# Keys and values from one projection, two sets of key buffers, values turned by transposes

**Profile.** One profiled execution on the slowest core, in us unless ns is written; L12 is line 12 of the kernel. 1 busy time (PEld: TensorE's weight loads), 2 busy tenths in 40 slices (PEclk: granted clock), 3 DMA queues, 4 the chain that ended last, 5 costly groups with the idle time before them and its releaser, 6 DMA issues.

```text
span 411.5 us, 10277 instructions
## 1 busy us (share of the span) xinstructions
PE 386.1 (94%) x3500; PEld 347.8 (85%) x3500; DVE 290.7 (71%) x1036; ACT 284.8 (69%) x873; POOL 304.4 (74%) x417
## 2 busy tenths in 40 slices
PE   7587987989999999999999999999999999889996
PEld 7576875969899898989899888988898989768995
DVE  2857686677976789477976688477966685567654
ACT  3487696577884878477975879487966796477132
POOL 4299889478985799759976799569965898477243
PEclk9889996999999999999999999999999999989999
DMA  7572601000100110010000110011000010000000
GB/s 225 198 299 105 211 20 45 12 2 2 29 2 15 41 30 0 2 53 4 28 1 16 40 30 2 1 53 30 2 2 20 9 27 2 14 15 25 2 27 25
DMA packets 13058, 17.15 MB, mean 42 GB/s; under 512 B 2384, under 2 KB 11344, under 8 KB 12880
## 3 DMA queue, kind: packets, MB, share of 16 engines
q1 hardware_dynamic: 12432, 15.78, 11.8%
q10 hardware_dynamic: 576, 0.73, 0.5%
HBM read 14.41 MB, written 2.10 MB: 40 GB/s over the span
## 4 chain that ended last, share of the span: by engine, by line
PE 74%; POOL 11%; DVE 5%; issue 4%; ACT 2%; DMA 2%; POOLq 1%; SPq 0%; DVEq 0%
PE G_ps L1093 16%; PE G_ps L1095 14%; PE G_ps L1094 14%; PE S_ps L1190 11%; PE O_ps L1223 10%; PE T_ps L1205 8%; POOL score L476 4%; POOL score L515 3%; DMA wkv_raw<-in_wkv 2%; POOL bias L465 1%; POOL y_l L506 1%; PE G_ps L1113 1%; DVE score L927 1%; PE T_ps L1231 1%; ACT wq_h L682 1%
## 5 line engine op out<-in xcount | busy, mean ns | idle before, releaser
L644 ACT ACTIVATE score<-score,neg_max 128x129 f32<-128x129 f32 (+1 forms) x256 | 113.3, 447 | 10.8 <-DVE neg_max L927 10.1
L476 POOL TENSOR_TENSOR score<-maskrow,bias 128x386 f32<-128x386 f32 x128 | 119.0, 952 | 1.7
L927 DVE CUSTOM_DVE_ANT_0 score<-S_ps,score 128x129 f32<-128x129 f32 (+1 forms) x256 | 76.2, 353 | 40.2 <-PE S_ps L1190 40.0
L515 POOL TENSOR_SCALAR score<-score,rdenom 128x128 f32<-128x128 f32 (+1 forms) x128 | 68.2, 544 | 27.7 <-DVE rdenom L935 26.3
L653 ACT ACTIVATE score<-score,rdenom 128x128 f32<-128x128 f32 (+1 forms) x128 | 51.1, 448 | 29.0 <-DVE rdenom L935 29.0
L1205 PE MATMUL T_ps<-ident,score 128*128 128x128 f32 x384 | 54.2, 278 | 7.5 <-POOL score L515 7.4
L1205 PEld LDWEIGHTS T_ps<-ident,score 128*128 128x128 f32 x384 | 43.7, 143 | 10.1 <-issue 9.0
L1223 PE MATMUL O_ps<-pT,v_live 128*64 128x256 f32 (+1 forms) x512 | 51.3, 345 | 0.0
L644 ACT ACTIVATION_READ_ACCUMULATOR score<-score,neg_max 128x1 f32 x256 | 48.5, 190 | 0.0
L1190 PE MATMUL S_ps<-k_h,q_h 64*128 64x130 f32 (+1 forms) x256 | 43.0, 332 | 5.4 <-DVE neg_max L927 3.6
L1223 PEld LDWEIGHTS O_ps<-pT,v_live 128*64 128x64 f32 x512 | 33.0, 142 | 15.5 <-issue 5.5
(11 more groups left out here) (112 smaller groups left out, 1123.7 us busy)
## 6 DMA issues: line engine op xcount, KB each, us to landing
xs<-in_x SPq DMA_DIRECT2D x8, 256.0 KB, 2.9
scratch<-in_q SPq DMA_DIRECT2D x4, 512.0 KB, 3.3
scratch<-in_s SPq DMA_DIRECT2D x4, 512.0 KB, 5.2
scratch<-in_x SPq DMA_DIRECT2D x8, 256.0 KB, 2.7
out_rows<-out_sb SPq DMA_DIRECT2D x16, 128.0 KB, 1.7
bias<-in_bias_rows SPq DMA_DIRECT2D x1, 1544.0 KB, 7.9
scratch<-in_wo SPq DMA_DIRECT2D x2, 512.0 KB, 3.7
bias<-in_bias_rows SPq DMA_DIRECT2D x1, 772.0 KB, 9.8
```

The costliest lines, as they stand in the source:

```text
L476: g.tensor_tensor(score[:, h % RING, :], maskrow[:, :], bias[:, h, :], ALU.subtract).then_inc(score_bias, 1)
L515: i = g.tensor_scalar(score[:, s, c:c + w], score[:, s, c:c + w], rdenom[:, s, qt:qt + 1], 1.0, ALU.mult, ALU.mult)
L644: a.activation(score[:, s, c:c + w], score[:, s, c:c + w], ACT.Exp, bias=neg_max[:, s, qt:qt + 1], scale=-1.0, accum_out=denom[:, s, qt:qt ...
L927: v.tensor_tensor_reduce(out=score[:, s, c:c + w], in0=S_ps[i][:, s0:s0 + w], in1=score[:, s, c:c + w], scale=1.0, scalar=3.0e38, op0=ALU. ...
```

**Timings so far.**

| what | value |
|---|---|
| median of 3 runs | 417.13 us (412.66 to 417.38) |
| profiled execution, its own time | 413.3 us |
| profiled span | 411.5 us |
| TensorE matmuls busy | 386.1 us (94%) |
| VectorE, ScalarE, GpSimd busy | 290.7, 284.8, 304.4 us |
| granted TensorE clock, whole span | 0.979 |
| chain that ended last | TensorE 74%, GpSimd 11%, VectorE 5% |

**Task.**

```python
# B=8 batches of N=256 rows of DIM=256; H=16 heads of DH=64, which share ONE key and ONE value head
xn = layernorm(x, g_in)
q  = (xn @ Wq).reshape(b, n, 16, 64).transpose(0, 2, 1, 3) * 64**-0.5
kv = xn @ Wkv                          # 256 x 128: columns 0-63 keys, 64-127 values
k, v = kv[..., :64], kv[..., 64:]
k, v = [null_key; k], [null_value; v]  # 257 keys
sim  = q k^T + bias, causal and padding masks
out  = softmax(sim) @ v                # per head
a    = layernorm(out.reshape(b, n, 1024) @ Wo, g_out)
h    = layernorm(a) * gamma + beta
y    = silu(h @ w1 + b1)               # 1024 wide, w1 and w2 dequantised from integers
return x + a + 0.5 * (y @ w2 + b2)
```

**Modification.** One projection with all 128 columns of the weights replaces the two: keys land in partitions 0 to 63 and values in 64 to 127. ScalarE copies them to a buffer `kvT` with the null value taken off, and from there makes the keys' high part for both halves of the partitions; VectorE makes the low parts. In the transposes of pair 1, two more transposes turn `kvT` into rows, and ScalarE and VectorE each copy one half of the values from there to `v_live`. Keys have two sets of buffers, by the parity of the batch. In the steady timetable the job KV moves from step 7, side A, to step 2, side B, and the jobs after it take other banks; the special timetables of the first and the last batches stay. The weights of keys and values come in one transfer instead of two.

```diff
@@ -55,9 +55,9 @@
 
 STEADY = [
     (0, "A", "F1", 2, 2, 0), (0, "B", "Q", 3, 0, 1), (1, "A", "F1", 3, 2, 2), (1, "B", "X", 0, -1, 0),
-    (2, "A", "W", 0, 1, 1), (3, "A", "Q", 0, -1, 2), (3, "A", "W", 1, 1, 0), (3, "B", "F2", 0, 2, 1),
-    (4, "B", "Q", 1, -1, 2), (5, "A", "F2", 1, 2, 0), (5, "A", "HT", 0, 1, 1), (6, "A", "F1", 0, 1, 2),
-    (6, "B", "Q", 2, -1, 0), (7, "A", "KV", 0, -1, 1), (7, "A", "F1", 1, 1, 2)]
+    (2, "A", "W", 0, 1, 1), (2, "B", "KV", 0, -1, 2), (3, "A", "Q", 0, -1, 0), (3, "A", "W", 1, 1, 1),
+    (3, "B", "F2", 0, 2, 2), (4, "B", "Q", 1, -1, 0), (5, "A", "F2", 1, 2, 1), (5, "A", "HT", 0, 1, 2),
+    (6, "A", "F1", 0, 1, 0), (6, "B", "Q", 2, -1, 1), (7, "A", "F1", 1, 1, 2)]
 SPECIAL = {
 
     -1: [(0, "A", "X", 0, -1, 0), (0, "A", "KV", 0, -1, 1), (0, "A", "Q", 0, -1, 2)],
@@ -142,8 +142,7 @@
 
         wq_h, wq_l = sb("wq_h", [P, KD, INNER], F32R), sb("wq_l", [P, KD, INNER], F32R)
 
-        wkv_h, wkv_l = sb("wkv_h", [P, KD, 3 * DH], F32R), sb("wkv_l", [P, KD, 3 * DH], F32R)
-        wk_h, wk_l, wv_h, wv_l = (wkv_h[:, :, 0:P], wkv_l[:, :, 0:P], wkv_h[:, :, P:], wkv_l[:, :, P:])
+        wkv_h, wkv_l = sb("wkv_h", [P, KD, 2 * DH], F32R), sb("wkv_l", [P, KD, 2 * DH], F32R)
         wo_h, wo_l = sb("wo_h", [P, PAIRS, DIM], F32R), sb("wo_l", [P, PAIRS, DIM], F32R)
         w1_h, w1_l = sb("w1_h", [P, KD, F], F32R), sb("w1_l", [P, KD, F], F32R)
         w2_h, w2_l = sb("w2_h", [P, FM, DIM], F32R), sb("w2_l", [P, FM, DIM], F32R)
@@ -154,7 +153,8 @@
 
         q_h, q_l = sb("q_h", [P, PAIRS, N], F32R), sb("q_l", [P, PAIRS, N], F32R)
 
-        k_h, k_l = sb("k_h", [P, C1 + 1], F32R), sb("k_l", [P, C1 + 1], F32R)
+
+        k_h, k_l = sb("k_h", [P, 2, C1 + 1], F32R), sb("k_l", [P, 2, C1 + 1], F32R)
         o_h, o_l = sb("o_h", [P, PAIRS, N], F32R), sb("o_l", [P, PAIRS, N], F32R)
         y_h, y_l = sb("y_h", [P, FM, N], F32R), sb("y_l", [P, FM, N], F32R)
 
...
@@ -387,8 +388,7 @@
                 if isinstance(b, int) and b == -1:
                     load_x(0)
                     wkv_rows = wkv.rearrange("(a p) n -> p a n", p=P)
-                    sp.dma_start(wkv_raw[:, :, DH:], wkv_rows).then_inc(wkv_in, 16)
-                    sp.dma_start(wkv_raw[:, :, 0:DH], wkv_rows[:, :, 0:DH]).then_inc(wkv_in, 16)
+                    sp.dma_start(wkv_raw[:, :, :], wkv_rows).then_inc(wkv_in, 16)
                     load_queries(0)
                     load_bias(1)
                     load_queries(1)
...
@@ -612,10 +613,23 @@
                     a.activation(q_h[:, 2 * j:2 * j + 2, :], G_ps[bank][:, :].rearrange("p (a n) -> p a n", a=2),
                                  ACT.Copy, scale=Q_SCALE).then_inc(q_hi, 1)
                 elif kind == "KV":
-                    if not first:
-
-                        act.wait_ge(scores_done, H * c)
-                    a.activation(k_h[:, 1:C1], G_ps[bank][:, 0:N], ACT.Copy).then_inc(k_hi, 1)
+                    if first:
+                        act.wait_ge(kv_zero, 1)
+                        act.wait_ge(kv_biased, 1)
+                    else:
+
+                        act.wait_ge(trans_done, PAIRS * (c - 1) + 2)
+
+                        act.wait_ge(k_ready, c)
+                        if c > 1:
+
+                            act.wait_ge(scores_done, H * (c - 1))
+                    a.activation(kvT[:, :], G_ps[bank][:, 0:N], ACT.Identity,
+                                 bias=kv_bias[:, :]).then_inc(kvT_done, 1)
+                    act.wait_ge(kvT_done, c + 1)
+                    for r in (0, DH):
+                        i = a.activation(k_h[r:r + DH, c % 2, 1:C1], kvT[0:DH, :], ACT.Copy)
+                    i.then_inc(k_hi, 1)
 
             def hidden(j, c):
 
@@ -661,6 +675,11 @@
 
                     act.wait_ge(pv_done, COUPLES * b + p // 2 - 1)
                 a.activation(pT[:, 2 * (p % 4), :], T_ps[0][:, 0:N + P], ACT.Copy).then_inc(pT_even, 1)
+                if p == 1:
+
+                    if not (isinstance(b, int) and b == 0):
+                        act.wait_ge(pv_done, COUPLES * b)
+                    a.activation(v_live[:, 0, :], T_ps[0][:, N + P + DH:N + 2 * P], ACT.Copy).then_inc(v_ready, 1)
 
             def o_high(b, q):
 
@@ -706,10 +725,12 @@
                     a.activation(denom[:, 0, :], halves[:, :], ACT.Exp)
                     lo, hi = BIAS_HEADS[0]
                     act.dma_start(bias[:, lo:hi, :], bias_rows[:, lo:hi, :]).then_inc(bias_in[0], 16)
-                    act.dma_start(row_sb[:, :], rows.broadcast_to([P, 2 * DIM + DH])).then_inc(rows_in, 16)
+                    act.dma_start(row_sb[:, :], rows.broadcast_to([P, 2 * DIM])).then_inc(rows_in, 16)
                     act.wait_ge(cols_in, 16)
-                    a.activation(k_h[:, 0:C1 + 1:C1], nk_col.broadcast_to([P, 2]), ACT.Copy).then_inc(nk_hi, 1)
-                    act.wait_ge(wkv_in, 32)
+                    for i in range(2):
+                        a.activation(k_h[:, i, 0:C1 + 1:C1], nk_col.broadcast_to([P, 2]), ACT.Copy).then_inc(nk_hi, 1)
+                    a.activation(kv_bias[DH:P, :], nv_col[DH:P, :], ACT.Copy, scale=-1.0).then_inc(kv_biased, 1)
+                    act.wait_ge(wkv_in, 16)
                     for kd in range(KD):
                         i = a.activation(wkv_h[:, kd, :], wkv_raw[:, kd, :], ACT.Identity,
                                          scale=gin_col[:, kd:kd + 1])
@@ -795,15 +816,10 @@
                                     ALU.subtract).then_inc(hT_split, 1)
                 elif kind == "KV":
                     dve.wait_ge(k_hi, c + 1)
-                    v.tensor_tensor(k_l[:, 1:C1], bank[:, 0:N], view(k_h[:, 1:C1]), ALU.subtract
-                                    ).then_inc(k_ready, 1)
-                    if not first:
-
-                        dve.wait_ge(v_ready, c)
-                    for t in range(TT):
-                        i = v.tensor_tensor(v_next[:, t, :], bank[:, N + t * DH:N + (t + 1) * DH],
-                                            nv_row[:, :], ALU.subtract)
-                    i.then_inc(kv_ready, 1)
+                    for r in (0, DH):
+                        i = v.tensor_tensor(k_l[r:r + DH, c % 2, 1:C1], kvT[0:DH, :], view(k_h[0:DH, c % 2, 1:C1]),
+                                            ALU.subtract)
+                    i.then_inc(k_ready, 1)
                 elif kind == "Q":
                     dve.wait_ge(q_hi, count("Q", j, c))
                     v.scalar_tensor_tensor(
@@ -940,6 +956,11 @@
                 if not (isinstance(b, int) and n < 4):
                     dve.wait_ge(pv_done, COUPLES * b + p // 2 - 1)
                 v.tensor_copy(pT[:, 2 * (p % 4) + 1, :], T_ps[1][:, 0:N + P]).then_inc(pT_odd, 1)
+                if p == 1:
+
+                    if not (isinstance(b, int) and b == 0):
+                        dve.wait_ge(pv_done, COUPLES * b)
+                    v.tensor_copy(v_live[:, 1, :], T_ps[1][:, N + P + DH:N + 2 * P]).then_inc(v_ready, 1)
 
             def o_low(b, q):
 
@@ -949,13 +970,6 @@
                                        in0=O_ps[:, :].rearrange("p (a n) -> p a n", a=2), scalar=nv_col[:, :],
                                        in1=view(o_h[:, 2 * r:2 * r + 2, :]), op0=ALU.add,
                                        op1=ALU.subtract).then_inc(o_split, 1)
-
-            def take_values(b):
-
-                if not (isinstance(b, int) and b == 0):
-                    dve.wait_ge(pv_done, COUPLES * b)
-                dve.wait_ge(kv_ready, b + 1)
-                v.tensor_copy(v_live[:, :, :], v_next[:, :, :]).then_inc(v_ready, 1)
 
             def dequantise(c):
                 dve.wait_ge(stage_in[c % 2], 16 + 16 * (c % 2) + 32 * ((c - 4) // 2 + 1))
...
@@ -1122,14 +1135,8 @@
                 elif kind == "KV":
                     pe.wait_ge(xT_split, c + 1)
                     for kd in range(KD):
-                        three(bank[:, 0:N], wk_h[:, kd, :], wk_l[:, kd, :], xT_h[:, kd, :], xT_l[:, kd, :],
-                              kd == 0, kd == KD - 1)
-                    for t in range(TT):
-                        rows = slice(t * P, (t + 1) * P)
-                        for kd in range(KD):
-                            last = three(bank[:, N + t * DH:N + (t + 1) * DH], xT_h[:, kd, rows],
-                                         xT_l[:, kd, rows], wv_h[:, kd, :], wv_l[:, kd, :],
-                                         kd == 0, kd == KD - 1)
+                        last = three(bank[:, 0:N], wkv_h[:, kd, :], wkv_l[:, kd, :], xT_h[:, kd, :],
+                                     xT_l[:, kd, :], kd == 0, kd == KD - 1)
                 elif kind == "W":
                     rows = slice(j * P, (j + 1) * P)
                     if isinstance(c, int) and c == 0:
@@ -1187,7 +1194,7 @@
                     cols = slice(qt * P, (qt + 1) * P)
                     for n, (q, k) in enumerate(((q_h, k_h), (q_h, k_l), (q_l, k_h))):
                         for i, r in enumerate(heads):
```

(36 more changed lines are left out.)

**Estimate beforehand.** TensorE, without a gap from 110 to 350 us, was taken to bind, with GpSimd limiting step 7's gain. Steady batches +2.4 us, batch 0 about -1.1 and weight load perhaps -0.5 made about +1 us: 416 us, range 408.5 to 420.

**After the run.** Change in run time: +1.1%.

| | before | after |
|---|---|---|
| median | 413.30 us (22 runs, 410.59 to 417.52) | 418.05 us (22 runs, 415.39 to 420.92) |
| ratio to before, 95% interval | | 1.0114 (1.009 to 1.0137) |
| profiled execution, its own time | 413.3 us | 417.2 us |
| profiled span | 411.5 us | 415.4 us |
| TensorE matmuls busy | 386.1 us | 381.0 us |

The account below looks back on a forecast made before the run.

Parts of the forecast that it names:

- the sum of +1 us: Whole kernel: +2.4 us for six steady batches, less about 1.1 us in batch 0 and perhaps 0.5 us at first weight load.
- TensorE's own work falls by 1.1 us a batch: Keys and values from the same matmuls, less two added transposes: TensorE's work falls 1.1 us a batch, 8 to 9 us in all.
- the wait for GpSimd takes most of it: Steps 7 to pair 0: of step 7's 2.04 us only about 0.56 us can be had; the rest becomes waiting for GpSimd.
- only 0.56 us of step 7's saving: Pair 0: GpSimd's normalisation ends 0.56 us before TensorE's transposes, so only that much of 2.04 us can be had.
- step 2 pays 0.95 us for its longer job: Step 2, where TensorE binds: the moved job adds 0.70 + 0.25 = 0.95 us, paid in full.
- this sum of +0.4 us for a steady batch: Each of six steady batches: step 2's 0.95 us against the 0.56 us to be had by pair 0, +2.4 us in all.
- batch 0 gives back 1.1 us: Batch 0: its job keeps its place, so it gives back about 1.1 us.
- a smaller first weight load: First weight load: being smaller, it gives back perhaps 0.5 us.
- The rival: GpSimd's run is elastic, shortening or starting earlier once step 7 is lighter: 408 us, 2.2% faster; chance 0.21 for over 2% faster.

**Why the prediction was wrong.**

The prediction was about 1 us of change in all, 416 us, and called within 2% the likeliest. The kernel before took 413.3 us in 22 runs and the changed one 418.05 us, ratio 1.0114 (1.009 to 1.0137): a small but clear slowdown where no change was forecast. The 416 us do not follow from the sum of +1 us, which gives 418.1 us on the 417.13 us of the three runs known then, and 414.3 us on the 413.3 us of the profiled one. That 418.05 us came out near them is luck: the change cost 4.75 us.

**The main cause.** The job of keys and values left step 7, at the head of a run of steps in which GpSimd works without a pause. TensorE's 2.07 us less work there came back as waiting for GpSimd and its followers (2.01 us in the three intervals behind it), while the job's 0.93 us in step 2, where TensorE has no wait, are paid in full. A steady batch grew from 45.37 to 46.24 us. Two runs show it. With the old separate projections moved to step 2, and nothing else of the change but the second set of key buffers, the kernel took 422.6 us (ratio 1.0199) with the same waits, 1.11 and 0.23 us. With parts of GpSimd's work cut to 8 of 256 columns in the changed kernel (the residual base, and the low part of the hidden values in batches 1 to 6), the waits of the steady batches vanished, a steady batch took 44.22 us and the kernel 406.97 us.

**That TensorE's own work falls by 1.1 us a batch was right.** With GpSimd's work cut it is 45.37 less 44.22 us, 1.15 us, and in step 2 the joint form takes 1.04 us less than the separate one (6.92 against 7.96 us).

**That the wait for GpSimd takes most of it was right in kind and too small in size.** The forecast was that GpSimd lets only 0.56 us of step 7's saving through by pair 0, and that step 2 pays 0.95 us for its longer job. The step that failed is this sum of +0.4 us for a steady batch. The 0.95 us were 0.93, but of the 0.56 us only 0.06 were left. Of the 2.07 us, 0.39 were left when pair 0 was transposed, near the 0.56 us of slack that the trace of before shows there. But the wait did not end there: another 0.33 us were lost at pair 1, where the trace of before had 2.42 us to spare, from the end of the normalisation at 296.74 us to the transposes (GpSimd, then TensorE, before):

```profile
295.34 1.40 POOL L515 TENSOR_SCALAR score<-score,rdenom 128x128 f32<-128x128 f32 x2
```

```profile
299.16 0.82 PE L1205 MATMUL T_ps<-ident,score 128*128 128x128 f32 x6
```

What was missing is the path by which GpSimd's lateness reaches pair 1 through other engines. Its x_rs for the next batch came late, and VectorE stood still for it before it could shift the scores of pair 1 (timeline of VectorE, after the change):

```profile
294.88 0.95 DVE L931 TENSOR_SCALAR xn<-xs,x_mv,x_rs 128x256 f32<-128x256 f32 x2 [1.43 <-POOL x_rs L480]
```

and at the end of that path the last part of the output projection waited for the low part of the attention output (VectorE, then TensorE's weight loads):

```profile
301.00 0.75 DVE L969 SCALAR_TENSOR_TENSOR o_l<-O_ps,col_sb,o_h 128x512 fp32r<-128x512 f32 x1 [0.31 <-ACT o_h L692]
```

```profile
301.81 0.19 PEld L1106 LDWEIGHTS G_ps<-wo_h,o_h 128*128 128x128 f32 x1 [0.30 <-DVE o_l L969]
```

This path was read off the traces. That it hangs on GpSimd's load is shown by the kernel with the residual base and the low part of the hidden values cut, where the interval of pair 1 fell back from 6.79 to 6.46 us. That cut also takes away GpSimd instructions from beside VectorE's, so it does not tell GpSimd's lateness from VectorE's slowing beside it (0.66 us before and 1.03 us after the change for one element-wise instruction of VectorE at this place). So a batch cost 0.80 us in the mean instead of 0.4. The first of the six cost more, 1.86 us from pair 2 of batch 1 to pair 2 of batch 2. Its first wait is longer, and TensorE's granted clock was 0.50 from 107 to 109 us, where the kernel before had 1.00 (timeline of TensorE, after the change):

```profile
105.43 0.85 PE L1214 MATMUL T_ps<-ident,score 128*128 128x128 f32 x6 [2.10 <-POOL score L515]
```

What the clock alone costs there wasn't separated. In all, the six batches cost 5.50 us in the profiled execution instead of 2.4.

**That batch 0 gives back 1.1 us was wrong in its path.** The joint form had its job in step 6 there, as before, and was forecast to save TensorE's time in full, with perhaps 0.5 us more from a smaller first weight load. But GpSimd set the time here too. TensorE's wait at the next transposes grew from 1.33 to 2.59 us, and they began 0.16 us later than before (timelines of TensorE, before and after):

```profile
56.85 0.85 PE L1205 MATMUL T_ps<-ident,score 128*128 128x128 f32 x6 [1.33 <-POOL score L515]
```

```profile
57.01 0.85 PE L1214 MATMUL T_ps<-ident,score 128*128 128x128 f32 x6 [2.59 <-POOL score L515]
```

Then the interval to the transposes of pair 7 grew from 3.67 to 4.83 us. Two things met in it. Behind the longer wait TensorE's granted clock fell to 0.50 from 59 to 65 us, where it had been 1.00 up to 65 us before, and the sixteen matmuls of the product with the values took 2.15 us where they had taken 1.52. And VectorE took 1.96 us for the two low parts of the keys, against 0.42 us for the one of before (timelines of VectorE, before and after):

```profile
57.04 0.42 DVE L798 TENSOR_TENSOR k_l<-G_ps,k_h 128x256 fp32r<-128x256 f32 x1
```

```profile
58.11 1.96 DVE L820 TENSOR_TENSOR k_l<-kvT,k_h 64x256 fp32r<-64x256 f32 x2 [0.82 <-ACT k_h L631]
```

The low parts alone are not the cause: with the joint form in step 7 and its keys made from PSUM they took 0.84 us here, the clock was 0.50 again, and the interval was still 4.73 us. In the profiled execution of the changed kernel the clock was not low near 70 us, where the kernel before had 0.50 from 66 to 72 us. So it was 1.60 us ahead at pair 1 of batch 1, which is the size that was forecast and not the reason. In the four other kernels with the joint form the clock was low both near 60 and from 70 to 72 us, the interval before pair 1 of batch 1 took 8.0 to 8.1 us instead of 6.41, and they were 0.15 to 0.92 us behind there. How often each case occurs is not known. The 0.5 us hoped for from the smaller first weight load did not appear; at the first transposes of batch 0 the changed kernel was 0.03 us behind.

**The rival, that GpSimd's run shares time with VectorE's and gives way once step 7 is lighter, fell.** Its instructions did change length, but with no gain. Two additions of mask and bias took 2.28 us where they had taken 1.85, and two normalisations 0.83 us where they had taken 1.15. GpSimd's busy time rose from 304.4 to 307.2 us.

**What to carry to other kernels.**

An engine that is busy 100% of a stretch is bound by its own work only as long as the others keep up. Before work is taken from one step, add up per step what the next slowest engine does and how long before its deadline it ends; that slack, not the work removed, is what the step can give. Moving work out of such a run into a step where the first engine has no wait costs its full length, so the move pays only if the run's pace-maker is lightened first: with parts of GpSimd's work left out, the same change was worth 1.15 us a batch.

A slack that looks ample two steps on is only the slack of the direct wait. Follow as well what the late engine releases on the others.

**What the runs showed of the hardware.**

An element-wise instruction of VectorE with both inputs in SBUF is slow beside GpSimd. The low part of the keys, 64 x 256 in float32, took 866 ns in the median (419 to 997) with both inputs in SBUF, and 418 ns (415 to 420) with one of them in PSUM. Two of them with both inputs in SBUF took 0.85 us at 15.17 us, where GpSimd had no instruction, and 1.74 us at 289.79 us beside its additions. With the joint form in step 7, making both parts of the keys from PSUM took the steady batch from 46.79 to 45.64 us and the kernel from 1.0171 to 1.0089 of the time before the change. The Trainium skill, page "SBUF — State Buffer", section "Who interferes with whom", says that "A DVE instruction with two SBUF inputs contends with a GpSimd instruction that reads SBUF". The 866 and 418 ns agree with it.

The same meeting works the other way. GpSimd's two additions of mask and bias took 2.28 us from 285.94 us on, after the change, while this VectorE instruction, both of whose inputs are in SBUF, fell into them:

```profile
286.62 0.88 DVE L868 SCALAR_TENSOR_TENSOR scratch<-scratch 128x512 f32<-128x512 f32 x1
```

The next pair of additions, at 291.88 us, took 2.30 us with another such instruction beside it. Before the change each pair took 1.85 us, and it was the normalisation behind them that was longer. Lengths read from one schedule are not those of the next when the instructions meet other partners.

TensorE's granted clock fell from its level of 2.4 GHz (1.00) to that of 1.2 GHz (0.50) around TensorE's long waits for GpSimd. In the kernel before it was 0.67 from 65 to 66 us and 0.50 from 66 to 72 us; the wait there was 2.49 us and ended at 66.17 us. After the change it was 0.50 from 59 to 65 us, behind a wait of 2.59 us that ended at 57.01 us, and again from 107 to 109 us, behind one of 2.10 us that ended at 105.43 us. A wait of 2.10 us at the same place was not followed by a fall with the separate projections in step 2, where the clock was 1.00 from 80 to 112 us. From 110 to 350 us it was 1.00 in both kernels, in spite of the new waits of about 1.1 us. So work taken from TensorE ahead of a wait can cost more than it saves: twice in the profiled execution after the change, the longer wait was followed by a stretch at half the clock that the kernel before did not have there.
